# The last three batches and the expert tiles of a decoder layer in another order of work, on all five engines

## The diff under test

The `last` part of each engine's list is replaced by another order of the same items; it now reaches to the tile steps of about tile 14 (on all engines), where before it ended at tiles 2 to 7 and the repeated pattern took over. No item, shape or transfer is added or taken away. TensorE's ring of banks is assigned anew by the new order. Of the waits, those of `act_gate_exp.2`, `bank:attend5`, `bank:ox1`, `dve_prepare.1`, `dve_route.5`, `dve_take.5`, `dve_tile.10`, `dve_tile.11`, `pool_kxblk.2` and `w1_copy.1:0` are put back, and `bank:probT21`, `dve_layernorm.1:4`, `dve_plan.1:3`, `dve_reciprocal.2:3`, `dve_route.9` and `dve_sum.2:5` are left out. ScalarE's list changes in the same way (not shown).

```diff
@@ -341,17 +340,18 @@
         PE_LAST = """
-            probT51:12 qx0:13 probT00:14 probT01:14 attend5:12 scores2:13 ox1:12 attend0:14 scores3:13
-            probT10:14 k0:15 probT11:14 scores4:13 q0:15 attend1:14 scores5:13 probT20:13 probT21:13 oa0:14
-            oa1:14 vx0:14 probT30:13 probT31:13 scores0:15 attend2:13 kx0:14 probT40:13 probT41:13 probT50:13
-            attend3:13 attend4:13 scores1:15 probT51:13 x1T0:14 ox0:13 qx0:14 v0:15 scores2:14 attend5:13 rk0:11
-            probT00:15 probT01:15 scores3:14 ox1:13 tot0:0 probT10:15 probT11:15 scores4:14 attend0:15
-            attend1:15 oa0:15 oa1:15 probT20:14 probT21:14 scores5:14 probT30:14 probT31:14 vx0:15 attend2:14
-            x1T0:15 attend3:14 qx0:15 ox0:14 scores2:15 probT40:14 probT41:14 probT50:14 probT51:14 scores3:15
-            scores4:15 attend4:14 attend5:14 scores5:15 spr0:0 probT20:15 probT21:15 probT30:15 attend2:15
-            ox1:14 probT31:15 probT40:15 attend3:15 probT41:15 probT50:15 probT51:15 ox0:15 attend4:15
-            attend5:15 rows:0 rk0:13 hid:0 rows:1 ox1:15 hid:1 y:0 rows:2 rows:3 y:1 hid:2 tot0:1 rk0:15 rows:4
-            hid:3 y:2 spr0:1
+            probT51:12 qx0:13 attend5:12 probT00:14 scores2:13 ox1:12 probT01:14 scores3:13 probT10:14 probT11:14
+            attend0:14 k0:15 scores4:13 q0:15 scores5:13 probT20:13 probT21:13 attend1:14 oa0:14 scores0:15 oa1:14
+            attend2:13 probT30:13 vx0:14 probT31:13 kx0:14 probT40:13 probT41:13 probT50:13 attend3:13 scores1:15
+            probT51:13 attend4:13 x1T0:14 ox0:13 v0:15 qx0:14 attend5:13 scores2:14 rk0:11 tot0:0 probT00:15
+            probT01:15 scores3:14 ox1:13 probT10:15 probT11:15 scores4:14 attend0:15 attend1:15 oa0:15 oa1:15
+            probT20:14 scores5:14 probT21:14 probT30:14 probT31:14 attend2:14 vx0:15 attend3:14 x1T0:15 ox0:14 qx0:15
+            probT40:14 probT41:14 probT50:14 scores2:15 attend4:14 probT51:14 scores3:15 scores4:15 probT20:15
+            scores5:15 probT21:15 attend5:14 spr0:0 ox1:14 probT30:15 attend2:15 probT31:15 probT40:15 probT41:15
+            attend3:15 probT50:15 attend4:15 probT51:15 ox0:15 rk0:13 attend5:15 rows:0 hid:0 rows:1 ox1:15 rows:2
+            hid:1 y:0 rows:3 y:1 hid:2 tot0:1 rk0:15 hid:3 rows:4 rows:5 y:2 hid:4 y:3 hid:5 rows:6 y:4 spr0:1 hid:6
+            rows:7 y:5 hid:7 y:6 rows:8 rows:9 y:7 hid:8 rows:10 hid:9 y:8 hid:10 rows:11 rows:12 y:9 hid:11 y:10
+            hid:12 rows:13 y:11 hid:13 rows:14 rows:15 y:12 hid:14
...
         DVE_LAST = """
...
-            wd:1 ln21:14 wd:2 mean20:15 ox1:15 r_gate_sum0:13 stats21:15 r_pick0:13 mean21:15 r_place0:13 wd:3
-            r_max0:15 r_is_max0:15 r_weigh0:15 bias:0 ln20:15 res:0 r_first0:15 stat:0 prepare2:0 ln21:15
-            r_onehot0:15 agg:0 prepare3:0 prepare4:0 eps:0 bias:1 r_gate0:13 plan0:1 plan1:1 r_pick0:15 res:1
-            plan2:1 plan3:1 plan4:1 plan5:1 plan6:1 plan7:1 wd:4 stat:1 plan8:1 plan9:1 plan10:1 plan11:1 agg:1
-            r_gate_sum0:15 r_place0:15 plan12:1 eps:1 norm:0 r_gate0:15 bias:2
+            reciprocal1:14 stats20:12 mean20:12 max2:13 less_max2:13 ox1:12 stats21:12 max3:13 less_max3:13 sum2:13
+            mean21:12 r_first0:11 max4:13 reciprocal2:13 less_max4:13 sum3:13 max5:13 reciprocal3:13 less_max5:13
+            sum4:13 oa0:14 reciprocal4:13 sum5:13 stats10:14 oa1:14 reciprocal5:13 mean10:14 stats11:14 max0:15
+            ln20:12 mean11:14 less_max0:15 r_onehot0:11 ln10:14 ln11:14 max1:15 ln21:12 less_max1:15 sum0:15
+            reciprocal0:15 ox0:13 sum1:15 max2:14 reciprocal1:15 less_max2:14 stats20:13 r_pick0:11 r_gate_sum0:11
...
+            sum4:14 mean11:15 less_max5:14 mean21:13 reciprocal4:14 ln10:15 ln11:15 sum5:14 r_gate0:11 reciprocal5:14
+            plan3:0 ln20:13 ox0:14 plan4:0 prepare0:0 plan5:0 max2:15 plan6:0 less_max2:15 plan7:0 r_max0:13 plan8:0
+            r_is_max0:13 ln21:13 max3:15 sum2:15 less_max3:15 prepare1:0 stats20:14 reciprocal2:15 r_weigh0:13 plan9:0
+            plan10:0 max4:15 sum3:15 plan11:0 less_max4:15 reciprocal3:15 mean20:14 max5:15 r_first0:13 less_max5:15
+            sum4:15 r_onehot0:13 plan12:0 reciprocal4:15 sum5:15 ox1:14 reciprocal5:15 wd:0 ln20:14 stats21:14
+            r_pick0:13 wd:1 ox0:15 stats20:15 mean21:14 ln21:14 wd:2 ox1:15 prepare2:0 mean20:15 stats21:15 mean21:15
+            r_place0:13 wd:3 r_max0:15 bias:0 r_is_max0:15 r_gate_sum0:13 res:0 prepare3:0 r_weigh0:15 r_first0:15
+            r_onehot0:15 r_gate0:13 bias:1 prepare4:0 plan0:1 plan1:1 wd:4 plan2:1 stat:0 agg:0 res:1 stat:1 plan3:1
+            plan4:1 agg:1 eps:0 plan5:1 wd:5 norm:0 plan6:1 bias:2 r_pick0:15 r_gate_sum0:15 ln20:15 plan7:1
+            r_place0:15 plan8:1 eps:1 r_gate0:15 plan9:1 plan10:1 res:2 stat:2 agg:2 wd:6 eps:2 plan11:1 bias:3 norm:1
+            res:3 stat:3 ln21:15 wd:7 bias:4 norm:2 res:4 plan12:1 wd:8 stat:4 bias:5 agg:3 agg:4 eps:3 bias:6 norm:3
+            eps:4 wd:9 norm:4 res:5 wd:10 bias:7 stat:5 agg:5 eps:5 res:6 wd:11 norm:5 bias:8 res:7 stat:6 agg:6
+            stat:7 eps:6 wd:12 agg:7 norm:6 res:8 stat:8 eps:7 norm:7 bias:9 wd:13 res:9 stat:9 agg:8 eps:8 agg:9
...
         POOL_LAST = """
-            x1r0:13 rstd21:12 scale2:13 kblk0:15 r_count0:11 scale3:13 scale4:13 scale5:13 rstd10:14 rstd11:14
-            r_count_tile1:11 kxblk0:14 r_count_tile2:11 r_count_tile3:11 scale0:15 scale1:15 clear0:0 rstd20:13
-            scale2:14 scale3:14 x1r0:14 rstd10:15 rstd11:15 rstd21:13 kxblk0:15 scale4:14 scale5:14 enter0:11
-            scale2:15 r_count0:13 scale3:15 r_count_tile1:13 rstd20:14 r_less_max0:13 r_count_tile2:13
-            r_count_tile3:13 scale4:15 scale5:15 gather:0 x1r0:15 gather:1 rstd21:14 gather:2 gather:3
-            r_count0:15 rstd20:15 rstd21:15 gather:4 gather:5 gather:6 r_less_max0:15 r_count_tile1:15
-            r_count_tile2:15 r_count_tile3:15 pow:0 enter0:13 gather:7 enter0:15
+            x1r0:13 scale2:13 kblk0:15 scale3:13 r_count0:11 scale4:13 scale5:13 rstd10:14 rstd21:12 rstd11:14
+            kxblk0:14 r_count_tile1:11 r_count_tile2:11 r_count_tile3:11 scale0:15 scale1:15 x1r0:14 scale2:14
+            scale3:14 rstd20:13 kxblk0:15 rstd10:15 rstd11:15 rstd21:13 scale4:14 scale5:14 enter0:11 scale2:15
+            r_less_max0:13 r_count0:13 clear0:0 rstd20:14 scale3:15 scale4:15 scale5:15 gather:0 r_count_tile1:13
+            r_count_tile2:13 r_count_tile3:13 gather:1 x1r0:15 gather:2 r_count0:15 gather:3 gather:4 rstd21:14
+            rstd20:15 rstd21:15 r_less_max0:15 gather:5 gather:6 r_count_tile1:15 r_count_tile2:15 r_count_tile3:15
+            enter0:13 pow:0 gather:7 enter0:15 pow:1 pow:2 gather:8 put:0 gather:9 pow:3 gather:10 put:1 pow:4
+            gather:11 put:2 gather:12 put:3 pow:5 put:4 gather:13 pow:6 pow:7 put:5 put:6 gather:14 gather:15 pow:8
+            pow:9 pow:10 put:7 put:8 gather:16 gather:17 put:9 pow:11 put:10
         """
         SP_LAST = """
-            load_x0:15 load_xres0:14 store_x0:10 store_x1:10 place_v0:13 load_e0:13 place_v1:13 place_v2:13 load_e1:13
-            place_v3:13 place_v4:13 load_e2:13 place_v0:14 load_e3:13 place_v1:14 load_xres0:15 store_x0:11 store_x1:11 place_v2:14
-            place_v3:14 place_v4:14 place_v0:15 place_v1:15 store_x0:12 store_x1:12 store_x0:13 place_v2:15
-            place_v3:15 place_v4:15 slots:0 slots:1 bias_row:0 slots:2 slots:3 slots:4 slots:5 store_x1:13
-            bias_row:1 store_x0:14 bias_row:2 slots:6 slots:7 bias_row:3 bias_row:4 store_x1:14 store_x0:15
-            store_x1:15 slots:8 slots:9 bias_row:5 slots:10
+            store_x0:10 load_xres0:14 place_v0:13 load_x0:15 place_v1:13 load_e0:13 store_x1:10 place_v2:13
+            place_v3:13 place_v4:13 place_v0:14 store_x1:11 store_x1:12 load_xres0:15 place_v1:14 place_v2:14
+            store_x0:11 place_v3:14 place_v4:14 place_v0:15 store_x0:12 load_e1:13 place_v1:15 place_v2:15 load_e2:13
+            store_x0:13 place_v3:15 load_e3:13 place_v4:15 slots:0 slots:1 slots:2 bias_row:0 slots:3 bias_row:1
+            bias_row:2 slots:4 bias_row:3 slots:5 bias_row:4 slots:6 bias_row:5 slots:7 slots:8 store_x1:13 bias_row:6
+            slots:9 slots:10 store_x1:14 store_x0:14 bias_row:7 bias_row:8 bias_row:9 slots:11 store_x1:15 slots:12
+            store_x0:15 bias_row:10 slots:13 bias_row:11 bias_row:12 bias_row:13 slots:14 slots:15 slots:16
+            bias_row:14 bias_row:15 bias_row:16
         """
```

More of the change, by code:

```diff
@@ L32 @@
 HELD = {
[L33 to L42, removed]
@@ L43 @@
-    "pe_hidden.1", "pe_job.5", "pe_scores.1:2", "pool_enter.1", "pool_enter.2", "pool_kblk.2", "pool_kxblk.2",
-    "pool_pow.1", "pool_route.2", "pool_route.4", "pool_rstd.3", "pool_rstd.4", "pool_rstd.5", "pool_x1r.1",
-    "sp_routing.1", "sp_routing.3", "sp_routing.4", "sp_routing.6", "w1_copy.1:0",
+    "act_gelu.1", "act_logits.1", "act_logits.2", "act_probT.2:00", "act_probT.2:10", "act_probT.2:20",
```

(38 more changed lines are left out.)

## The computation

```python
x = _layernorm(x + _L0_attn_ref(x, W_qkv, W_out))          # 16 batches of 256 rows, width 256, 16 heads,
                                                           # segments of 128, every second key
x = _layernorm(x + _L0_xattn_ref(x, ctx_1024, ctx_1024,    # 77 keys per batch
                                 Wq, bq, Wk, bk, Wv, bv, Wo, bo))
# feed-forward: the one best expert of 14 per row
logits = x @ router_w
assignments = jnp.argmax(logits, axis=-1)
weights = softmax(logits)[assignments]
hid = gelu(x @ w1 + b1)                                    # width 512
all_out = hid @ w2 + b2
x = _layernorm(x + all_out[assignments] * weights)
```

## The kernel as it stood

| | before |
|---|---|
| median of the runs | 593.36 us |
| the profiled execution | 594.32 us, span 592.6 us |
| TensorE matmul busy | 563.0 us (95%) |
| VectorE busy | 466.9 us (79%) |
| GpSimd busy | 410.8 us (69%) |
| ScalarE busy | 342.0 us (58%) |
| mean granted TensorE clock | 0.976 |

### One profiled run, no edit

How to read it: one execution, slowest core, us unless ns; L and a number is a source line. 1 busy time by engine, 2 the same in 40 slices (tenths; PEclk the granted TensorE clock), 3 DMA queues, 4 the chain that set the end, 5 groups by cost and what they waited for, 6 DMA issues and landing times.

```text
span 592.6 us, 16673 instructions
## 1 busy us (share of the span) xinstructions
PE 563.0 (95%) x5608; PEld 476.8 (80%) x5608; DVE 466.9 (79%) x1071; ACT 342.0 (58%) x842; POOL 410.8 (69%) x554
## 2 busy tenths in 40 slices
PE   7989999999999999999999999889969999999994
PEld 5867788787788788788788778668959999999993
DVE  3778999999999999999999999865455556556574
ACT  2456676666676575665666657545725555555551
POOL 4446675677677777678668776775776668668685
PEclk9899999999999999999999999959979999999998
DMA  7403133433234235334234242114463223334220
GB/s 216 162 23 84 50 91 86 95 89 109 46 101 145 43 87 164 25 84 147 57 80 125 79 62 58 32 22 119 63 90 97 78 71 93 79 90 109 69 59 2
DMA packets 77140, 50.11 MB, mean 85 GB/s; under 512 B 39670, under 2 KB 71418, under 8 KB 77056
## 3 DMA queue, kind: packets, MB, share of 16 engines
q1 hardware_dynamic: 71712, 40.60, 28.0%
q0 software_dynamic: 5344, 8.44, 5.5%
HBM read 40.55 MB, written 10.60 MB: 86 GB/s over the span
## 4 chain that ended last, share of the span: by engine, by line
PE 65%; POOL 13%; issue 10%; DVE 6%; ACT 2%; DMA 2%; POOLq 1%; DVEq 0%; SPq 0%; ACTq 0%
PE ps_r L820 14%; PE ps_r L738 12%; PE ps_r L970 8%; PE ps_s L954 8%; PE ps_s L760 4%; PE ps_r L900 4%; PE ps_r L805 4%; POOL token_lists L1579 4%; POOL prob L1496 3%; PE ps_s L751 3%; PE ps_r L793 2%; POOL out L1609 2%; POOL rs L1617 2%; PE ps_r L877 2%; PE ps_r L902 2%
## 5 line engine op out<-in xcount | busy, mean ns | idle before, releaser
L1496 POOL TENSOR_TENSOR prob<-prob,rden 128x616 f32<-128x616 f32 (+1 forms) x96 | 138.3, 1449 | 54.5 <-DVE rden L1171 53.8
L997 ACT COPY probT<-ps_r 128x512 f32<-128x512 f32 x192 | 86.7, 479 | 48.4 <-PE ps_r L738 46.5
L1139 DVE TENSOR_REDUCE mx<-ps_s 128x8 f32<-128x616 f32 (+1 forms) x96 | 88.8, 924 | 19.7 <-PE ps_s L751 12.9
L1017 ACT ACTIVATE prob<-prob 128x616 f32<-128x616 f32 (+1 forms) x96 | 79.5, 834 | 33.1 <-DVE prob L1150 33.0
L1159 DVE TENSOR_REDUCE den<-prob 128x8 f32<-128x616 f32 (+1 forms) x96 | 88.5, 922 | 7.0 <-ACT prob L1017 5.7
L738 PE MATMUL ps_r<-ident,prob 128*128 128x128 f32 (+1 forms) x576 | 89.6, 284 | 4.6 <-POOL prob L1496 4.0
L1150 DVE TENSOR_TENSOR prob<-ps_s,mx 128x616 f32<-128x616 f32 (+1 forms) x96 | 89.8, 935 | 4.5 <-PE ps_r L738 3.0
L954 PEld LDWEIGHTS ps_s<-xgT,w1b 128*128 128x128 f32 x720 | 88.2, 194 | 2.5 <-issue 0.3
L954 PE MATMUL ps_s<-xgT,w1b 128*128 128x128 f32 x720 | 88.7, 277 | 0.2 <-ACT xgT L1105 0.2
L970 PE MATMUL ps_r<-w2s,hT 128*128 x360 | 87.0, 386 | 1.4 <-DVE yb L1399 1.1
L738 PEld LDWEIGHTS ps_r<-ident,prob 128*128 128x128 f32 (+1 forms) x576 | 67.0, 144 | 20.4 <-issue 13.3
(11 more groups left out here) (158 smaller groups left out, 1027.2 us busy)
## 6 DMA issues: line engine op xcount, KB each, us to landing
w1s<-in_w SPq DMA_DIRECT2D x28, 256.0 KB
w2s<-in_w SPq DMA_DIRECT2D x28, 256.0 KB
b2r<-in_b SPq DMA_DIRECT2D x45, 128.0 KB, 3.3
xT<-in_x_cols SPq DMA_DIRECT2D x16, 256.0 KB, 3.0
xres<-in_x SPq DMA_DIRECT2D x16, 256.0 KB
x_rows<-x2s SPq DMA_DIRECT2D x32, 128.0 KB, 2.4
xkT<-in_xk_cols SPq DMA_DIRECT2D x16, 128.0 KB, 2.7
ctxT<-in_ctx_cols SPq DMA_DIRECT2D x16, 77.0 KB, 3.4
```

The source lines that it names most:

```text
L997: nc.scalar.copy(probT[0:rows, par, first:last], src[0:rows, 0:last - first]).then_inc(pT_copied[kind].sem, 1)
L1017: nc.scalar.activation(prob[:, n % 3, 0:width], prob[:, n % 3, 0:width], ACT.Exp, scale=SCALE).then_inc(exp_done[kind].sem, 1)
L1139: nc.vector.tensor_reduce(m, s, axis=AX, op=ALU.max).then_inc(max_done[kind].sem, 1)
L1496: nc.gpsimd.tensor_tensor(p, p, rden[:, par, 0:heads, None].to_broadcast([P, heads, width]), ALU.mult).then_inc(scaled[kind].sem, 1)
```

## A guess before measuring

The prediction saw TensorE not full in two places, the last batch's softmax and a wait for gathered rows. A gain of 1.5 to 2.5 us there and a 0.5 us charge summed to -1.5 us: 591.8 us, range 586.5 to 597.

## Measured

The edit cost 3.2% of the run time.

The kernel after takes 612.04 us (median of 10 runs, 609.80 to 614.77), beside 592.9 us (589.39 to 596.93) of the kernel before in the same runs. The ratio is 1.0323, with a 95% interval of 1.0288 to 1.0358. The profiled execution took 610.44 us, with a span of 608.7 us.

The account below looks back on a forecast made before the run.

Parts of the forecast that it names:

- From the stall on TensorE is full until the drain, so what is gained there should reach the end.: Expert tiles, after TensorE's 3.54 us wait for gathered rows: time gained there was to shorten the whole run.
- the sign: Whole kernel: predicted faster, by a sum of -1.5 us.
- The gather then leaves about 1.3 - 0.6 = 0.7 us sooner.: GpSimd, expert tiles: `gather:8` ahead of `put:0` but behind a second `pow`, so issued about 0.7 us sooner.
- The place ahead of `put:0`: GpSimd, expert tiles: `gather:8` no longer behind `put:0`, the 1.3 us in 1.3 - 0.6 = 0.7 us.
- `y:6` fills part of the wait, but `rows:9` is asked for as well, and the half clock stays: a gain of 1.5 to 2.5 us.: TensorE, row wait at 430 to 440 us: `y:6` (about 2 us) fills part, `rows:9` waits too; gain 1.5 to 2.5 us.
- the half clock behind the stall: TensorE, 440 to 450 us, after the row wait: lower clock, worth some 2.5 us, probably stays.
- In the attention stage the order on VectorE changes little in sum: VectorE, attention: a `sum` replaces small steps between a `max` and its subtraction; little change in sum.
- the clearing: Clearing of row buffers, 1.38 us, moved from slack time to just before `scale3:15`, which TensorE needs; charged 0.5 us.
- The other side as it was written: Last softmax held up; `norm:0`, `norm:1` delay weight copies, TensorE stalls twice more: about 599 us; slower by over 1%: 0.11.
- the 1.5 us of gain: Whole kernel: the predicted sum of -1.5 us, from the expert-tile gain and the charge for clearing row buffers.

## Review

### Why the prediction was wrong

**The main cause.** 13.3 of the 19.1 us come from the new order behind tile 8, on all engines together: with the new lists up to tile 8 and the old pattern from there, the kernel took 598.7 us instead of 612.0 us. The gathers start too late for TensorE there. TensorE is ready for the rows of tile 14 2.0 us after their gather is issued, and for those of tile 15 1.8 us before (in the kernel before, the gathers lead by 9.3 and 5.4 us). It waits 2.19 and 4.55 us, and then works at a granted clock of 0.50 (eight y matmuls in 3.62 us instead of 1.89 us). The kernel took 612.0 us, the one before 592.9 us.

**What makes them late has two parts.** One is GpSimd's own order: it stands 4.26 us at `gather:11` with two puts behind it that could go, and issues puts later, between the gathers. With GpSimd's old order alone the kernel took 607.8 us. GpSimd's new order alone, among old lists, cost 7.4 us, but by another way: `pow:8` stands behind `gather:15` and the drain ahead of that gather, VectorE waits 6.23 us for it, and TensorE 3.97 us for VectorE. The other part is a pair. VectorE's new list has `eps:5` and `res:6` behind the weight copy `wd:10` and behind `bias:7`; TensorE's new list does two rows and a y before `hid:8`, which `wd:10` waits for. VectorE stood 4.98 us there, and GpSimd behind it. With GpSimd's and VectorE's old order behind tile 8 the kernel took 600.0 us, with GpSimd's, TensorE's and ScalarE's 600.3 us; with GpSimd's old order and `hid:8` moved alone it took 608.7 us, no less than without the move, since `y:7` then held `bias:7` up.

Beside the order, the program's drain of GpSimd ahead of `gather:15` takes part: GpSimd is idle 5.39 us there. With GpSimd's old order, alone or with others, `rows:14` no longer waits, and the wait left at `rows:15` (3.81 us with GpSimd's alone, 0.76 and 1.54 us in the kernels of 600.3 and 600.0 us) stands behind that drain. No run moved it or left it out, so how much of the 4.55 us it makes isn't shown.

**"From the stall on TensorE is full until the drain, so what is gained there should reach the end."** (The drain is here the end of the last tiles, not GpSimd's.) This step failed, and with it the sign. It was true of the kernel before. The prediction priced the new lists as far as tile 10 and put what they do behind it at nothing, without a reason, though they go on to about tile 14. From `hid:0` to `hid:16` the kernel after takes 80.1 us, 69.9 before.

**"The gather then leaves about 1.3 - 0.6 = 0.7 us sooner."** Wrong: `gather:8` started 29.0 us after `hid:0` instead of 28.2 us. The place ahead of `put:0` was worth what it said: from `enter0:15` to `gather:8` it is 6.15 us instead of 6.98 us. But `enter0:15` itself started 22.9 us after `hid:0` instead of 21.2 us. Half of these 1.6 us came from `enter0:13`, 0.8 us later; 0.5 us from `pow:0`, which now stands behind `enter0:13`; and 0.3 us from behind `gather:7`, where GpSimd waits 1.37 us for VectorE's gate values (in the kernel before, 0.86 us for its own step).

**`y:6` fills part of the wait, but `rows:9` is asked for as well, and the half clock stays: a gain of 1.5 to 2.5 us.** The mechanism was there, but it saved nothing: the waits at tiles 8 and 9 are 2.63 and 1.22 us, 3.85 us in all, instead of 3.54 us. The kernel with the new order up to tile 8 and the old one from there takes 69.6 us from `hid:0` to `hid:16`, the same as before within 0.3 us. What it gained and lost stands in two stretches. In the first 30 us after `hid:0` TensorE is idle 4.2 us instead of 1.7 us. In the next 16 us it is idle 2.9 us instead of 3.5 us, and the granted clock is 1.00 instead of 0.79. So the half clock behind the stall, which was to stay, went away there (with the whole new order it is 0.89), and small waits ahead of it took the gain.

**"In the attention stage the order on VectorE changes little in sum", 0.5 us for the clearing.** Too small. From the transposes of batch 13 to `hid:0` the kernel before takes 69.9 us and the kernel after 73.5 us, 3.6 us more; with the attention lists put back it was 69.6 us, and the other kernels with the new ones took 71.6 to 74.8 us. TensorE waits 2.34 us for VectorE's softmax at the longest (2.02 us before), and 1.01 us for GpSimd's scaling of the probabilities. The waits that the change restores aren't the reason: the kernel with 69.6 us keeps every wait that either kernel keeps. The clearing shows no cost: it ran 1.37 us from 391.55 us on, the wait of 1.01 us had ended at 391.34 us, and TensorE waits for nothing on GpSimd between the clearing and `hid:0`. Which of the other moved items costs the 3.6 us isn't settled: no run moved one of them alone.

**The other side as it was written** (VectorE's items held up behind a `norm`, weight copies late, 599 us, the strongest rival in the prediction) had the right kind of cause, an item that waits for another engine and holds up ready ones behind it, but at the wrong tiles, in the other direction (the weight copy holds up the normalization), and with about a third of the size. Of the 19.1 us, 13.3 us behind tile 8 and 3.6 us in the attention make 16.9 us; the other 2.2 us aren't assigned, and the 3.6 us come from single profiles, with 1.7 to 4.9 us in the other kernels with the same attention lists. A small thing beside it: 593.36 us less the 1.5 us of gain is 591.9 us, where the prediction says 591.8 us.

### What to carry to other kernels

In a queue that issues in order, ask of every item not only what it waits for but what stands ready behind it: a put that is ready should be ahead of a gather that may wait, and the normalization of an old tile ahead of a weight copy for a new one. When a written order replaces a repeated pattern, measure the lead of each prefetch (its issue to when its user is ready for it) tile by tile over all of the written part. Here the lead was 8.4 us at tile 11 and 2.9 us at tile 12, still without a wait, and TensorE stood two tiles later. A repeated pattern behind a disturbed start may be the safer choice: it brought the kernel back to 69.6 us where the written order took 80.1 us.

### What the runs showed that wasn't expected

The costs of single lists don't add up. With GpSimd's order put back (607.8 us), putting back VectorE's too gave another 7.8 us, TensorE's and ScalarE's instead 7.5 us, and all of them together only 9.1 us. Whether GpSimd's list adds up with the others isn't resolved: it alone gave 4.2 us, all but it 5.9 us, and all five 13.3 us, or 5.3, 6.7 and 13.3 us by the ratios.

The part ahead of the changed lists isn't still either. The transposes of batch 13 started at 334.1 to 337.3 us in the profiled runs, though the lists up to there are the same, so a difference of about 3 us between two single profiles says nothing by itself; stretches between two marks of one run say more, though the four kernels with the very same lists up to `hid:0` took 71.6 to 73.9 us from these transposes to `hid:0`.

GpSimd stood idle 3.8 to 5.4 us at the drain ahead of `gather:15` in these kernels. In the kernel before it was hidden, with leads of 9.3 and 5.4 us at the tiles 14 and 15; in the kernel after it stands on TensorE's path. With the new GpSimd list and the other lists old, it came to TensorE by a `pow` that stood behind it instead of by the gathered rows.
